# First FFN split into an up pass beside the weights' quantiser and a down pass

### Which function is being tuned?

```python
def fp4_quant_dequant(x):            # blocks of 16 along the last dim
    xb = x.reshape(shape[:-1] + (shape[-1] // 16, 16))
    scale = jnp.max(jnp.abs(xb), axis=-1, keepdims=True) / 6.0
    scale = jnp.maximum(scale, jnp.float32(1e-12))
    xn = xb / scale
    idx = jnp.searchsorted(_MID, jnp.abs(xn))
    return (_GRID[idx] * jnp.sign(xn) * scale).reshape(shape)

def fp4_linear(x, w):
    return jnp.einsum('bsk,nk->bsn', fp4_quant_dequant(x), fp4_quant_dequant(w))

def ffn(x):                          # 1024 -> 2816 -> 1024
    h = jax.nn.silu(fp4_linear(x, w_gate)) * fp4_linear(x, w_up)
    return fp4_linear(h, w_down)

x = x + 0.5 * ffn(layernorm(x))      # first FFN: the change acts here
x = x + attention(layernorm(x))      # linear causal attention, 16 heads of 64,
                                     # q, k through silu and rotation, gated, normalised, Wo
x = x + 0.5 * ffn(layernorm(x))      # second FFN, the same weights
```

### What was edited?

The first FFN becomes two passes. The up pass keeps all 16 transposed x tiles and works chunk by chunk (with the weights' pieces in the order of the chunks): in a schedule of 101 slots each slot has a (tile, chunk) of gate and up sums, some pieces of the weights' quantiser, and in some slots an x tile. Each h chunk is stored to HBM in fp32, and each chunk's quantised gate and up weights are stored in bf16 for the second FFN. The down pass loads h tile by tile, quantises it (scaling on GpSimd, lowering and rounding on ScalarE), transposes it, and sums into two alternating pairs of PSUM banks. The attention's weights are now cast straight into SBUF during the down pass, and its first x tiles are loaded and normalised there; the second FFN's up weights, 8 of 22 parts of its down weights and three x tiles are loaded at the attention's last but one tile. The memory plan is rearranged to allow this. Parts left out below are buffer declarations and index helpers.

```diff
-WPIECES = ([("g", r, 0, DM) for r in range(NKI)] + [("u", r, 0, DM) for r in range(NKI)]
+WPIECES = ([(n, r, 0, DM) for m0, mw in CH for n in "gu"
+            for r in range(m0 // TILE, (m0 + mw) // TILE)]
            + [("d", r, c, w) for r in range(DK) for c, w in ((0, 1024), (1024, 1024), (2048, 768))])
+NP = len(WPIECES)
+
+GU = ([(t, 0) for t in range(4)] + [(t, 1) for t in range(4)]
+      + [(t, c) for t in range(4, NT) for c in (0, 1)]
+      + [(t, c) for c in (2, 3) for t in range(NT)]
+      + [(t, c) for t in range(NT) for c in (4, 5)])
+NGU = len(GU)
+NU = {u: n for n, u in enumerate(GU)}
+LEAD = 4
+SLOTS = LEAD + NGU + 1
+FLUSH = 84
+XSLOT = {-2: 0, -1: 1, 0: 3, 1: 4, 2: 5, 3: 6}
+XSLOT.update({t: 2 * t + 2 for t in range(4, NT)})
+XSTEP = {s: t for t, s in XSLOT.items()}
+HSTEP = {90: (0, "A"), 92: (0, "B"), 94: (1, "A")}
+
+
+def pieces_by(s):
+
+    if s < 3:
+        return 3 * (s + 1)
+    if s < 8:
+        return min(11 + 2 * (s - 3), 19)
+    if s < 36:
+        return 19 + (s - 8) // 4 + 1
+    if s < 68:
+        return 26 + (s - 35) * 29 // 32
+    return min(55 + (s - 67) * 13 // 16, NP)
+
+
...
+def grids_by(s):
+
+    return NP if s >= FLUSH else max(0, pieces_by(s) - 2)
+
+
...
+    psd2 = PS("psd2", 1024, F32)
+    pst.close()
     psg = [PS(f"psg{i}", 512, F32) for i in range(2)]
     psu = [PS(f"psu{i}", 512, F32) for i in range(2)]
     psd = PS("psd", 1024, F32)
...
+        for s in range(SLOTS):
+            t = XSTEP.get(s, -2)
+            if t >= -1 and t + 5 < NT:
+                y.wait_ge(*at("x_normed0", t + 1))
+                load_x(t + 5)
+            for i in pieces_in(s):
+                if i >= 2 and i + 3 < NP:
+                    y.wait_ge(*at("w_quantised", i - 2))
+                    load_w(i + 3)
+            n = s - LEAD
+            if n in [NU[(0, c)] for c in range(6)]:
+                c = GU[n][1]
+                m0, mw = CH[c]
+                for w in "gu":
+                    y.wait_ge(*at("w_resident", last_piece(c, w)))
+                    landed(y.dma_start(out=s_w[w][:, DK * m0:DK * (m0 + mw)],
+                                       in_=Wc[w][c % 3][:, 0:DK * mw]), f"st_c{w}{c % 3}", c)
+            if n >= 1:
+                t, c = GU[n - 1]
+                m0, mw = CH[c]
+                y.wait_ge(*at("h_made0", n - 1))
+                landed(y.dma_start(out=s_h[rows(t), m0:m0 + mw], in_=hc[(n - 1) % 4][:, 0:mw]),
+                       f"st_h{(n - 1) % 4}", n - 1)
+            if 60 <= s < 64:
+                t = s - 60
+                y.wait_ge(*at("x_normed0", NT - 4 + t))
+                landed(y.dma_start(out=xin0[t][:], in_=dx[rows(t), :]), f"ld_xin0_{t}", NT + t)
+            if FLUSH + 2 <= s < FLUSH + 5:
+                if s == FLUSH + 2:
+                    y.wait_ge(*at("w_quantised", NP - 1))
+                    y.wait_ge(*at("turned0", TURN0[("w", NP - 1)]))
+                load_h(y, s - FLUSH - 2)
+
+    def load_h(y, t):
+        if t == 2:
+            y.wait_ge(*at("gu0", NU[(NT - 1, 3)]))
+            for w in "gu":
+                y.wait_ge(*at(f"st_c{w}0", 3))
+        n = NU[(t, 5)]
+        y.wait_ge(*at(f"st_h{n % 4}", n))
+        y.wait_ge(*at(f"st_h{(n - 1) % 4}", n - 1))
+        landed(y.dma_start(out=hin[t % 3][:], in_=s_h[rows(t), :]), f"ld_hin{t % 3}", t)
+
+    def down_traffic(y):
+        for k in range(NT + 2):
+            if k + 3 < NT:
+                y.wait_ge(*at("hq_made0", k, "B"))
+                load_h(y, k + 3)
+            t = k - 2
+            if t >= 0:
+                y.wait_ge(*at("x_added0", t))
+                landed(y.dma_start(out=s_x1[rows(t), :], in_=xin0[t % 4][:]),
+                       f"st_x0_{t % 4}", t)
+            if 4 <= k + 1 < NT:
+                y.wait_ge(*at(f"st_x0_{(k - 3) % 4}", k - 3))
+                landed(y.dma_start(out=xin0[(k + 1) % 4][:], in_=dx[rows(k + 1), :]),
+                       f"ld_xin0_{(k + 1) % 4}", NT + k + 1)
+            if k < 8:
+                ks = slice(k * FFI, (k + 1) * FFI)
+                landed(y.dma_start(out=s_w["d"][:, ks], in_=Wd0[:, ks]), "st_w")
+            if 5 <= k < 8:
+                t = k - 5
+                if t == 0:
+                    y.wait_ge(*at("gu0", NGU - 1))
+                    for c in (3, 4, 5):
+                        for w in "gu":
+                            y.wait_ge(*at(f"st_c{w}{c % 3}", c))
+                y.wait_ge(*at(f"st_x0_{t % 4}", t))
+                landed(y.dma_start(out=xl[t][:], in_=s_x1[rows(t), :]), f"ld_xl{t % 3}", t)
 
...
-            if f == 0 and t < 12:
-                for k in (2 * t, 2 * t + 1):
-                    n, ks = "gud"[k // 8], slice(k % 8 * FFI, (k % 8 + 1) * FFI)
-                    landed(y.dma_start(out=s_w[n][:, ks], in_=Z0["W" + n][:, ks]), "st_w")
 
     def attention_traffic(y):
+        y.wait_ge(*at("x_added0", NT - 1))
+        y.wait_ge(*at("st_w"))
         for t in range(NT - 4, NT):
             y.wait_ge(*at(f"st_x0_{t % 4}", t))
-        for t in range(3):
-            landed(y.dma_start(out=xl[t][:], in_=s_x1[rows(t), :]), f"ld_xl{t % 3}", t)
-        for n in "qkvo":
-            y.wait_ge(*at("st_a" + n))
-            landed(y.dma_start(out=aw[n][:].rearrange("p (k c) -> p k c", c=DM),
-                               in_=s_a[n].rearrange("(k p) c -> p k c", p=128)), "ld_a" + n)
-        y.wait_ge(*at("st_w"))
-        landed(y.dma_start(out=Z1["Wg"][:], in_=s_w["g"]), "ld_Wg1")
+        y.wait_ge(*at("down0", NT - 1))
+        landed(y.dma_start(out=z["Wg"][:], in_=s_w["g"]), "ld_Wg1")
...
+            if c == NT - 2:
+                y.wait_ge(*at("P", PUSE[("g1", NG - 1, 0)]))
+                y.wait_ge(*at("x_normed", NT - 1))
+                landed(y.dma_start(out=z["Wu"][:], in_=s_w["u"]), "ld_Wu1")
+                for t in range(3):
+                    y.wait_ge(*at(f"st_xr{t % 2}", t))
+                    landed(y.dma_start(out=z["xin"][t][:], in_=s_x2[rows(t), :]),
+                           f"ld_xin1_{t}", t)
+                landed(y.dma_start(out=z["Wd"][:, 0:DLATE], in_=s_w["d"][:, 0:DLATE]),
+                       "ld_Wd1")
         for c in (NT - 2, NT - 1):
             y.wait_ge(*at("att_added", c))
             landed(y.dma_start(out=s_x2[rows(c), :], in_=xr[c % 2][:]), f"st_xr{c % 2}", c)
-        y.wait_ge(*at("intra", NT - 1, 1))
-        landed(y.dma_start(out=Z1["Wu"][:], in_=s_w["u"]), "ld_Wu1")
         y.wait_ge(*at("wo", NT - 1, 1))
-        landed(y.dma_start(out=Z1["Wd"][:], in_=s_w["d"]), "ld_Wd1")
-        for t in range(3):
-            y.wait_ge(*at(f"st_xr{t % 2}", t))
-            y.wait_ge(*at("att_added", NT - 1))
-            y.wait_ge(*at(f"st_xr{NT % 2}", NT - 2))
-            y.wait_ge(*at(f"st_xr{(NT - 1) % 2}", NT - 1))
-            landed(y.dma_start(out=Z1["xin"][t][:], in_=s_x2[rows(t), :]), f"ld_xin1_{t}", t)
+        landed(y.dma_start(out=z["Wd"][:, DLATE:], in_=s_w["d"][:, DLATE:]), "ld_Wd1")
 
 
...
+    def up_tensor(t):
+        for s in range(SLOTS):
+            for i in grids_in(s - 1):
+                t.wait_ge(*at("w_quantised", i))
+                turn0(t, ("w", i), wq[i % 3], 0, WPIECES[i][3] // 128)
+            if XSTEP.get(s - 1, -1) >= 0:
+                i = XSTEP[s - 1]
+                t.wait_ge(*at("xq_made0", i))
+                turn0(t, ("x", i), xq0, 0, 8)
+            n = s - LEAD
+            if 0 <= n < NGU:
+                i, c = GU[n]
+                mw = CH[c][1]
+                if i == 0:
+                    for w in "gu":
+                        t.wait_ge(*at("w_resident", last_piece(c, w)))
+                if c == 0:
+                    t.wait_ge(*at("turned_out0", TURN0[("x", i)]))
+                if n >= 2:
+                    t.wait_ge(*at("h_made0", n - 2))
+                for w, ps, name in (("g", psg, "gate0"), ("u", psu, "gu0")):
+                    for kk in range(DK):
+                        m = t.matmul(ps[n % 2][:, 0:mw], xqT0[i][:, kk * 128:(kk + 1) * 128],
+                                     Wc[w][c % 3][:, kk * mw:(kk + 1) * mw],
+                                     start=(kk == 0), stop=(kk == DK - 1))
+                    done(m, name, n)
+
+    def down_tensor(t):
+        def h_turn(i):
+            t.wait_ge(*at("hq_made0", i, "A"))
+            turn0(t, ("h", i, 0), hq0, 0, 8)
+            t.wait_ge(*at("hq_made0", i, "B"))
+            turn0(t, ("h", i, 1), hq0, 8, 8)
+            turn0(t, ("h", i, 2), hq0, 16, 6)
+
+        h_turn(0)
+        for i in range(NT):
+            if i + 1 < NT:
+                h_turn(i + 1)
+            t.wait_ge(*at("turned_out0", TURN0[("h", i, 2)]))
+            if i == 0:
+                t.wait_ge(*at("w_resident", NP - 1))
+                t.wait_ge(*at("h_made0", NGU - 1))
+            if i >= 2:
+                t.wait_ge(*at("x_added0", i - 2))
+            ps = (psd, psd2)[i % 2]
+            for hf in range(2):
+                for kk in range(NKI):
```

(265 more changed lines are left out.)

240 lines of the change are left out of this document (162 added, 78 removed).

### What did one profiled run look like?

How to read it: one execution, slowest core, us unless ns; L and a number is a source line. 1 busy time by engine, 2 the same in 40 slices (tenths; PEclk the granted TensorE clock), 3 DMA queues, 4 the chain that set the end, 5 groups by cost and what they waited for, 6 DMA issues and landing times.

```text
span 1768.4 us, 25908 instructions; the slowest of 8 cores (1758.5 to 1768.4 us)
## 1 busy us (share of the span) xinstructions
PE 1373.9 (78%) x8664; PEld 768.4 (43%) x8800; DVE 1165.4 (66%) x1534; ACT 786.6 (44%) x1013; POOL 295.1 (17%) x349
## 2 busy tenths in 40 slices
PE   1222225999999999956699999941399999999996
PEld 1221212455455545424466666620154545454453
DVE  6998974776767676623577776630467777777763
ACT  4888872434343433313355555430234343444341
POOL 4777760000000000000122221110000000000000
PEclk9999998999999999978799999975699999999998
DMA  5445449723131312019222211218100101010000
GB/s 158 151 143 175 143 110 112 125 78 93 57 114 57 114 57 69 13 64 320 93 73 72 73 61 53 68 37 256 64 25 25 48 25 48 25 40 34 35 14 24
DMA packets 35648, 147.91 MB, mean 84 GB/s; under 512 B 4096, under 2 KB 4352, under 8 KB 34880
## 3 DMA queue, kind: packets, MB, share of 16 engines
q1 hardware_dynamic: 34976, 137.61, 24.0%
q0 software_dynamic: 544, 8.65, 4.3%
HBM read 112.44 MB, written 50.86 MB: 92 GB/s over the span
## 4 chain that ended last, share of the span: by engine, by line
PE 66%; DVE 18%; DMA 5%; issue 5%; ACT 2%; SPq 2%; DVEq 1%; POOL 1%; ACTq 0%; another core or an unknown queue 0%; POOLq 0%
PE psd L365 17%; PE psg L352 17%; PE psu L352 17%; PE psP L434 5%; DVE wbm L897 4%; DVE wq L915 4%; PE psT L325 3%; PE psP L455 3%; DMA xin<-s_x 2%; DVE wsh L900 2%; DMA xl<-s_x 2%; PE psP L548 2%; SPq L268 1%; PE psY L410 1%; DVE qr L1048 1%
## 5 line engine op out<-in xcount | busy, mean ns | idle before, releaser
L352 PE MATMUL psu<-Wu,xqT 128*128 128x512 bf16 x1535 | 336.5, 362 | 0.1
L352 PE MATMUL psg<-Wg,xqT 128*128 128x512 bf16 (+1 forms) x1474 | 328.0, 365 | 6.2 <-ACT xqT L721 3.0
L365 PE MATMUL psd<-Wd,hqT 128*128 128x512 bf16 x1376 | 310.3, 382 | 5.2 <-ACT hqT L731 3.6
L352 PEld LDWEIGHTS psu<-Wu,xqT 128*128 128x128 bf16 x1536 | 150.5, 98 | 155.5 <-issue 2.5
L308 PE MATMUL psT<-ident,wq 128*128 128x128 bf16 x528 | 67.1, 306 | 193.1 <-DVE wq L915 193.1
L365 PEld LDWEIGHTS psd<-Wd,hqT 128*128 128x128 bf16 x1408 | 138.3, 98 | 171.8 <-issue 8.1
L352 PEld LDWEIGHTS psg<-Wg,xqT 128*128 128x128 bf16 x1536 | 147.5, 99 | 139.0 <-issue 9.4
L1149 POOL TENSOR_TENSOR wl<-wl,wiv 128x1024 f32<-128x1024 f32 (+1 forms) x68 | 176.9, 2602 | 75.1 <-DVE wiv L903 75.1
L715 ACT ACTIVATE sg<-psg 128x512 f32<-128x512 f32 x192 | 107.8, 562 | 172.5 <-PE psg L352 171.9
L1159 POOL TENSOR_SCALAR rs<-mv 128x1 f32<-128x1 f32 x32 | 8.7, 273 | 870.4 <-DVE mv L952 870.3
L973 DVE TENSOR_TENSOR hB<-sg,psu 128x512 f32<-128x512 f32 (+1 forms) x96 | 57.3, 597 | 135.2 <-PE psu L352 135.2
(11 more groups left out here) (106 smaller groups left out, 2124.7 us busy)
## 6 DMA issues: line engine op xcount, KB each, us to landing
wl<-wgate SPq DMA_DIRECT2D x22, 512.0 KB, 3.6
wl<-wup SPq DMA_DIRECT2D x22, 512.0 KB, 3.6
xin<-x SPq DMA_DIRECT2D x16, 512.0 KB, 6.5
wl<-wdown SPq DMA_DIRECT2D x16, 512.0 KB, 3.5
s_x<-xin SPq DMA_DIRECT2D x16, 512.0 KB, 2.7
xl<-s_x SPq DMA_DIRECT2D x16, 512.0 KB, 5.9
xr<-s_x SPq DMA_DIRECT2D x16, 512.0 KB, 4.5
s_x<-xr SPq DMA_DIRECT2D x16, 512.0 KB, 2.6
```

Of the source, the lines that this page charges most:

```text
L352: m = t.matmul(ps[n % 2][:, 0:mw], xT[:, kk * 128:(kk + 1) * 128], z["W" + w][:, kk * FFI + m0:kk * FFI + m0 + mw], start=(kk == 0), stop= ...
L365: m = t.matmul(psd[:, hf * 512:(hf + 1) * 512], z["hqT"][:, kk * 128:(kk + 1) * 128], z["Wd"][:, kk * DM + hf * 512:kk * DM + (hf + 1) * 512],
```

### What were the times without the change?

| what | value |
| --- | --- |
| median of 3 runs | 1769.19 us |
| the profiled execution | 1770.01 us |
| its span, slowest core (all: 1758.5 to 1768.4) | 1768.4 us |
| TensorE (PE) busy | 1373.9 us, 78% |
| VectorE (DVE) busy | 1165.4 us, 66% |
| ScalarE (ACT) busy | 786.6 us, 44% |
| GpSimd (POOL) busy | 295.1 us, 17% |
| mean granted TensorE clock of the cores | 0.95 |
| HBM read and written | 112.44 MB and 50.86 MB |

### Faster or slower?

Faster: a run takes 2.9% less time than it did.

The kernel after takes 1719.78 us against 1769.22 us before (medians of four executions each), a ratio of 0.9714 (95% interval 0.9695 to 0.9733). It is faster by 2.9%, a quarter of the gain forecast (1562 us, range 1520 to 1620). Some executions were disturbed on one die, one of the four of the kernel after among them; its other three took 1716.0 to 1721.1 us, and the ratios and every time that is given for an experiment are of undisturbed executions alone.

What follows compares the result with a forecast made beforehand. VectorE was taken to bound the quantiser and TensorE the first FFN. Overlapping them, 670 us against 784, gives 114 us, and the borders 55 and 38: 1769 - 114 - 55 - 38 = 1562 us, range 1520 to 1620.

Steps and rivals of the forecast that it cites:

- That it gets faster: Whole kernel: faster than before with chance 0.97, within 0.2% 0.01, slower 0.02.
- the two passes: Up and down pass in place of quantiser and first FFN: 670 us against 784, a gain of 114 us.
- The up pass: Gate and up matmuls over the weights' quantiser: 465 us, both engines wanting nearly the same time per slot after the first quarter.
- The work of the up pass: VectorE 390 us (pieces 250, x tiles 80, products 60); TensorE's gate and up matmuls 331 us.
- The granted clock: Both passes: gaps halve TensorE's clock, matmuls double to about 1,020 us, time about 1,910 us; chance of slower 0.02.
- The down pass: Down sums with h loaded back: TensorE 180 us, VectorE nearly 11 us a tile, taken as 205 us.
- The borders: Before attention and second FFN: earlier weights and statistics remove some 55 of 68 us and some 38 of 52 us.

### Why was the prediction wrong?

- **That it gets faster** was right (1719.8 us against 1769.2), but not by the part that was to give most. The size was wrong by a factor of four: 207 us were forecast, 49 came. Of the 207, the two passes were to give 114 us, and they lost 18.8 (they end at 802.6 us, where the first FFN ended at 783.8). What was gained came from the borders alone, the stretches before the attention and before the second FFN.
- **The up pass, the step that failed.** The forecast put VectorE's work at 390 us and TensorE's at 331, and added some 75 us for the slow start and for waits across five engines in order: 465 us. The first down sum began at 563.9 us, 99 us later. The waits had been named, but no cycle of them was worked out. The main cause of the small gain is the order of ScalarE's instructions. ScalarE took the rounding of an x tile, which waits for GpSimd's 2.7 us scaling, ahead of the silu of a finished sum. VectorE's product and all that stood behind it waited for the silu. So one serial chain VectorE, GpSimd, ScalarE, VectorE set the pace: four slots took 25.3 us where TensorE had by estimate some 15.5 us of work. With ScalarE's rounding one slot later, and nothing else changed, the kernel took 1684.6 to 1691.2 us, some 31 us less. With that and the two changes of the down pass told below it took 1651 us; with the rounding also ahead of ScalarE's copies, and nothing else changed, 1629 us. With all changes of order together (the rounding one slot later and ahead of the copies, the first h halves too, the copies of h first in the down pass, the four casting loads spread) the first down sum began at 498.6 us, 65 of the 99 us earlier, and the kernel took 1624 us: 96 of the 158 us between forecast and result came back. VectorE's, ScalarE's and GpSimd's busy times over the two passes stayed within 0.5 us.
- **The work of the up pass** was misread twice, and the two errors nearly cancel. A weights' piece was priced at 3.7 us of VectorE, but 225.8 us for 68 pieces are 3.3; VectorE was busy 364.6 us in the up pass and not 390. TensorE's 331 us left out the weights' transposes, which had kept it busy for 67.1 us in the quantiser before; it was busy 389.9 us, part of it at the lower clock. So the larger of the two was 390 us as forecast, by luck and on the other engine.
- **The granted clock.** The forecast named as its way to be slower that gaps halve the clock over both passes (1,910 us). That did not come, but part of it did: the granted clock was 0.88 between 142 and 270 us and is 0.96 with all changes of order together, where only waits were taken away, so most of that loss followed from the gaps. It adds to their price: over both passes TensorE's busy time fell from 580.9 to 552.9 us for the same matmuls.
- **The down pass** was put at 205 us and took 238.7 us. Two terms were mis-sized. First, the copies that TensorE's turns wait for stood behind the rounding of the next tile's half B, so a tile took 14.9 us in place of 11.2; with the copies first it is 11.7 us (9.5 us of sums and 2.2 us of turns and copies). Second, the casting loads of the attention's weights all began behind tile 3 and held up h, whose loads stood in the chain with 19, 29 and 28 us. With the copies moved alone the kernel took 1705 us and the down pass 229; with the casts spread alone it took 1709 us and the down pass 228, since a tile still took 14.5 us. With both, and the rounding in the up pass one slot later, the down pass took 209 us. Even then loads of h stand in the chain, two of 25 us, so the casting loads were not all that held h up.
- **The borders** were to give 93 us (55 and 38) and gave 73.6. The first was wrong: the forecast took the first attention matmul in the chain, at 852.6 us, for the first projection, 68 us behind the last down sum. But TensorE had begun the projections at 804.1 us, 20.3 us behind it, and stood later, for 13.9 us at most, for x tiles behind a 5.6 MB load of weights. The chain shows only what ended last, so a stretch with a long DMA in it is not an idle stretch:

```profile
L434 PE MATMUL psP<-xnT,awq x512: 269/273/418, 804.1 to 1123.2; 128*128 128x256 bf16 x171
```

This is the tile's answer for psP in the kernel before (durations in ns as least, median, most; then the first and last start). Up to the attention's last sum the kernel gained 31 us in place of 55. Between that sum's end and the second FFN's first sum it gained 42 us (56.4 before, 14.1 after) where 38 were forecast: the first x tiles there had been behind 37.5 us of loads.

- **The second FFN** was taken as unchanged, and is: 511.6 and 512.2 us.
- **What stays open.** With all changes of order the kernel is still 62 us above the forecast. By the traces 33 us of it lie in the up pass, whose last 43 us have TensorE busy for only 21.6 us while the first h tile is quantised, 5 us in the down pass, and some 22 us at the borders. What holds the up pass there was not isolated: the rounding of the first h halves one slot later gave back 5 us. Whether h through HBM would bound the down pass once the casts are gone was not tried. In the chain of that last run three loads of h still stand, with 16.1, 25.0 and 21.6 us.

### What carries over to other kernels?

When two stages that are bound by different engines are interleaved, the larger of their busy times is the floor and not the forecast: write down the cycle of waits through the in-order engines for one slot, with every duration, and compare its length with the floor. On each engine put first what others are waiting for and is already possible (here the silu and the copies), and last what has to wait for a slow helper. A border should be priced from the first and last start of the instructions themselves, not from the chain.

### What did the runs show of the hardware?

GpSimd and VectorE hold each other up. The block scale of half B, over 128 x 80 values, takes 1094 ns on average in the first FFN of the kernel after, where GpSimd scales half A beside it, and 202 ns in the second FFN, where GpSimd does not:

```profile
L1208 DVE TENSOR_SCALAR shh0B<-bmh 128x80 f32<-128x80 f32 x16 | 17.5, 1094 | 1.7
...
L1208 DVE TENSOR_SCALAR shh<-bmh 128x80 f32<-128x80 f32 x16 | 3.2, 202 | 1.7
```

One instance, first on VectorE and then on GpSimd (start us, duration):

```profile
730.13 1.22 DVE L1208 TENSOR_SCALAR shh0B<-bmh 128x80 f32<-128x80 f32 x1
```

```profile
727.17 4.13 POOL L1556 TENSOR_TENSOR hin<-hin,ivh0A 128x1536 f32<-128x1536 f32 x1 [10.85 <-DVE ivh0A L1211]
```

VectorE's ends at 731.35 us, right behind GpSimd's at 731.30. Its block maximum, which lies within the same GpSimd instruction, takes 1.47 us where it takes 1.49 in the second FFN. The Trainium skill, page "SBUF — State Buffer", section "SBUF: two separate sides", says that VectorE and GpSimd share a pair of ports under an exclusive lock, for VectorE's instructions in a two-port mode or, against a GpSimd instruction that reads SBUF, with two inputs in SBUF; whichever starts first has the pair for its whole instruction. On the small scaling the trace agrees, though it does not show in which mode that instruction ran. The delay costs (1094 - 202) x 16 = 14 us of VectorE over the 16 tiles.

The other direction costs more, and lies in the serial chain. GpSimd's scaling of half A takes 4.13 us in the row above, where VectorE's quantising step with two inputs in SBUF (hq, 1.69 us) began 0.23 us before it. The first one of the kernel after had no such step beside it:

```profile
501.04 2.81 POOL hin L1556
```

On x tiles and pieces of 1024 columns it is 1.93 us alone (the x tile at 29.12 us) and 2.72 beside that step (the x tile at 155.75). So 0.8 us of each such step in the up pass, and 1.3 us of half A's in the down pass, is the two engines' overlap. No experiment here kept them apart.

The other surprise is how much a gap costs TensorE. In the slots at the end of the up pass of the kernel after, the first eight matmuls behind idle stretches of 5.98 and 6.73 us take 3.57 us and later eight 1.73 us. The granted clock is 0.50 in the first of these stretches (508.65 to 512.20 us) and 1.00 from 514 to 520 us, the two levels of 1.2 and 2.4 GHz:

```profile
508.65 3.57 PE psg L513 x8
...
539.41 1.73 PE psu L513 x8
```

Behind an idle stretch of 1.55 us, at 518.18 us, the matmuls did not slow.
